# Half of the large pairs of a split-float32 product by Strassen's seven half products

### What is the reference?

```python
x, adj         # float32: x is 4096 x 512, adj is 4096 x 4096
weight, bias   # 512 x 512, 512
support = x @ weight
output  = adj @ support + bias
h       = x + output
result  = (h - mean(h)) / sqrt(var(h) + 1e-5)      # over the 512 features of each row
```

### Which lines change?

The pairs are of two kinds, in the order SWSWSWWSWWSS. S is a pair as before. In a W pair, block 0 and block 1 are the two halves of the contraction, the features and the rows are halved too, and the 2 x 2 product of halves is done with seven half products (Strassen, in the form with shared sums) in place of eight: 7 half products x 2 feature blocks x 3 split products = 42 matmuls of 256 columns. For that VectorE forms eight quarter-size sums out of the raw operands (four instructions of 512 columns or less, and one more of 512), and the splits are of 6 raw quarters (1,536 columns) and 8 summed ones (2,048 columns); the sums of a W pair are split after the raw part of the pair that follows. Four of the seven products are gathered over all W pairs in the `acc` banks of PSUM, and three in `agg`; they are joined by one ScalarE copy and four VectorE instructions of 512 columns while the last pairs run, and one addition for each feature block joins them to `agg`. `hi` and `lo` are rings of 44 quarters (11 blocks). The last two pairs are multiplied one after the other, only the last one feature block by feature block. Weight, bias, the rows for the residual and the identity are loaded behind all operands, and GpSimd's addition of the bias waits for the split weight. The first row tile's products with `weight` are in another order.

```diff
 OPENING = 2 * KB
 SINGLES = 4 * KB
+SEVEN = "SWSWSWWSWWSS"
+KINDS = "O" * OPENING + "s" * (SINGLES - OPENING) + SEVEN
 PIECES = [(b, b + 1) for b in range(SINGLES)] + [(b, b + KB) for b in range(SINGLES, BLOCKS, KB)]
+COLUMNS = {"O": 4, "s": 4, "S": 8, "W": 14}
+X, ADJ = 0, 1
 RAW_BLOCKS = 12
-PART_BLOCKS = 8
-END_PIECES = 2
-X, ADJ = 0, 1
-MAIN_PIECES = len(PIECES) - END_PIECES
-WEIGHT_AFTER = 12
-RESIDUAL_AFTER = 15
+PART_QUARTERS = 44
+BLOCK_QUARTERS = 4
+SUMS = 8
+LAST_PIECE = len(PIECES) - 1
+LAST_MAIN = LAST_PIECE - 1
 WARM_COLUMNS = 256
 WARM_UP = 20
 PAIR = FEATURES + ROWS
-assert END_PIECES * KB <= PART_BLOCKS and SINGLES <= PART_BLOCKS and FBLOCKS == TILES
+SEVEN_ORDER = [(0, X, 1), (0, X, 0), (0, ADJ, 0), (1, X, 0), (1, ADJ, 0), (1, X, 1), (1, ADJ, 1), (0, ADJ, 1)]
+SEVENTHS = [i for i, kind in enumerate(KINDS) if kind == "W"]
+LAST_SEVEN = SEVENTHS[-1]
+assert len(KINDS) == len(PIECES) and FBLOCKS == TILES == 2 * KB and FEATURES == ROWS
+assert KINDS[LAST_PIECE] == KINDS[LAST_MAIN] == "S"
...
+def homes():
+
+    taken, found, first = [], [], 0
+    for kind in KINDS:
+        if first + COLUMNS[kind] > PART_QUARTERS:
+            first = 0
+        behind = first + COLUMNS[kind]
+        older = [i for i, (a, z) in enumerate(taken) if a < behind and first < z]
+        taken.append((first, behind))
+        found.append((first, max(older) if older else None))
+        first = behind
+    return found
...
+HOMES = homes()
+IDLE = next(q for q in range(PART_QUARTERS - SUMS + 1)
+            if all(q + SUMS <= HOMES[i][0] or HOMES[i][0] + COLUMNS["S"] <= q for i in (LAST_MAIN, LAST_PIECE)))
...
-        raw = sb("raw", [P, RAW_BLOCKS, 2, FEATURES])
-        hi = sb("hi", [P, PART_BLOCKS, 2, FEATURES], FP32R)
-        lo = sb("lo", [P, PART_BLOCKS, 2, FEATURES], FP32R)
+        raw = sb("raw", [P, RAW_BLOCKS * BLOCK_QUARTERS, HALF])
+        hi = sb("hi", [P, PART_QUARTERS * HALF], FP32R)
+        lo = sb("lo", [P, PART_QUARTERS * HALF], FP32R)
+        sums = sb("sums", [P, 2, SUMS, HALF])
...
-        agg_hi = sb("agg_hi", [P, FBLOCKS, ROWS], FP32R)
-        agg_lo = sb("agg_lo", [P, FBLOCKS, ROWS], FP32R)
...
-        y = sb("y", [P, TILES, FEATURES])
-        normal = sb("normal", [P, TILES, FEATURES])
...
+        agg_hi = hi[:, IDLE * HALF:(IDLE + SUMS) * HALF].rearrange("p (f c) -> p f c", f=FBLOCKS)
+        agg_lo = lo[:, IDLE * HALF:(IDLE + SUMS) * HALF].rearrange("p (f c) -> p f c", f=FBLOCKS)
+        y = sums[:, 0].rearrange("p (t h) c -> p t (h c)", h=2)
+        normal = sums[:, 1].rearrange("p (t h) c -> p t (h c)", h=2)
+        joined = w_raw
+        part_products = acc[:].rearrange("p m (f c) -> p m f c", f=2)
...
+                    if KINDS[before] == "W":
+                        sp.wait_ge(crossed_ready, SEVENTHS.index(before) + 1)
...
-                if i == WEIGHT_AFTER - 2:
-                    sp.dma_start(w_raw[:], weight_blocks).then_inc(weight_landed, DMA)
-                if i == WEIGHT_AFTER:
-                    sp.dma_start(bias_all[:], bias.unsqueeze(0).to_broadcast([P, FEATURES])).then_inc(bias_landed, DMA)
-                    sp.dma_start(residual[:], x_tiles).then_inc(rows_landed, DMA)
-                    sp.dma_start(eye_raw[:], identity).then_inc(eye_landed, DMA)
+                    sp.dma_start(raw_piece(i), double_blocks[:, i - SINGLES]).then_inc(landed[i], DMA)
+            sp.dma_start(w_raw[:], weight_blocks).then_inc(weight_landed, DMA)
+            sp.dma_start(bias_all[:], bias.unsqueeze(0).to_broadcast([P, FEATURES])).then_inc(bias_landed, DMA)
+            sp.dma_start(residual[:], x_tiles).then_inc(rows_landed, DMA)
+            sp.dma_start(eye_raw[:], identity).then_inc(eye_landed, DMA)
...
+            pool.wait_ge(w_lo_ready, 1)
             pool.wait_ge(bias_landed, DMA)
...
+                    if HOMES[i][1] is not None:
+
+                        act.wait_ge(pieces_multiplied, HOMES[i][1] + 1)
+                    if kind == "W":
+                        nc.scalar.activation(quarters(hi, i, 0, 6), raw_quarters(i, 1, 7), ACT.Copy).then_inc(hi_ready, 1)
+                    else:
+                        nc.scalar.activation(quarters(hi, i, 0, COLUMNS[kind]), raw_piece(i), ACT.Copy).then_inc(hi_ready, 1)
+                if KINDS[i - 1] == "W":
+
+                    w = SEVENTHS.index(i - 1)
+                    act.wait_ge(differences_ready, w + 1)
+                    act.wait_ge(edges_ready, 2 * w + 2)
+                    act.wait_ge(corners_ready, w + 1)
+                    act.wait_ge(crossed_ready, w + 1)
+                    nc.scalar.activation(quarters(hi, i - 1, 6, 14), sums[:, w % 2], ACT.Copy).then_inc(sums_hi_ready, 1)
+
+            act.wait_ge(weight_landed, DMA)
+            nc.scalar.activation(w_hi[:], w_raw[:], ACT.Copy).then_inc(w_hi_ready, 1)
+            act.wait_ge(eye_landed, DMA)
+            nc.scalar.activation(eye[:], eye_raw[:], ACT.Copy).then_inc(eye_ready, 1)
+
+            act.wait_ge(w_lo_ready, 1)
+            act.wait_ge(part_products_complete, 1)
+            nc.scalar.activation(joined[:, 0:2, 0:HALF], part_products[:, 0], ACT.Copy).then_inc(first_product_copied, 1)
 
             for f in range(FBLOCKS):
-                act.wait_ge(agg_complete, f + 1)
-                nc.scalar.activation(agg_hi[:, f], agg[:, f], ACT.Copy).then_inc(agg_hi_ready, 1)
+                act.wait_ge(joined_added, f + 1)
+                nc.scalar.activation(agg_hi[:, f], joined[:, f], ACT.Copy).then_inc(agg_hi_ready, 1)
+
+            act.wait_ge(residual_ready, TILES)
+            nc.scalar.activation(residual_hi[:], residual[:, LAST, HALF:FEATURES], ACT.Copy).then_inc(residual_hi_ready, 1)
...
+                elif kind == "W":
+
+                    w = SEVENTHS.index(i)
+                    s = sums[:, w % 2]
+                    if w > 1:
+                        dve.wait_ge(sums_lo_ready, w - 1)
+                    dve.wait_ge(landed[i], DMA)
+                    nc.vector.tensor_tensor(s[:, 0:2], raw_quarters(i, 0, 3, 2), raw_quarters(i, 1, 8, 6),
+                                            ALU.subtract).then_inc(differences_ready, 1)
+                    nc.vector.tensor_tensor(s[:, 2:3], raw_quarters(i, 0, 1), raw_quarters(i, 5, 6),
+                                            ALU.add).then_inc(edges_ready, 1)
+                    nc.vector.tensor_tensor(s[:, 3:4], raw_quarters(i, 6, 7), raw_quarters(i, 7, 8),
+                                            ALU.subtract).then_inc(edges_ready, 1)
+                    dve.wait_ge(differences_ready, w + 1)
+                    nc.vector.tensor_tensor(s[:, 4:6], raw_quarters(i, 5, 7), s[:, 0:2], ALU.add).then_inc(corners_ready, 1)
+                    dve.wait_ge(hi_ready, i - OPENING + 1)
+                    low(quarters(lo, i, 0, 6), raw_quarters(i, 1, 7), quarters(hi, i, 0, 6)).then_inc(lo_ready, 1)
+                    dve.wait_ge(corners_ready, w + 1)
+                    nc.vector.tensor_tensor(s[:, 6:8], raw_quarters(i, 3, 5), s[:, 4:6],
+                                            ALU.subtract).then_inc(crossed_ready, 1)
                 else:
                     dve.wait_ge(hi_ready, i - OPENING + 1)
-                    nc.vector.tensor_tensor(lo[:, part], raw[:, source], hi[:, part].bitcast(FP32),
-                                            ALU.subtract).then_inc(lo_ready, 1)
-                if i == WEIGHT_AFTER:
-                    dve.wait_ge(w_hi_ready, 1)
-                    nc.vector.tensor_tensor(w_lo[:], w_raw[:], w_hi[:].bitcast(FP32), ALU.subtract).then_inc(w_lo_ready, 1)
-                if i == RESIDUAL_AFTER:
-                    dve.wait_ge(residual_hi_ready, 1)
-                    nc.vector.tensor_tensor(residual_lo[:], residual[:, LAST, HALF:FEATURES],
-                                            residual_hi[:].bitcast(FP32), ALU.subtract).then_inc(residual_lo_ready, 1)
-
-            for f in range(FBLOCKS):
-                dve.wait_ge(agg_hi_ready, f + 1)
-                nc.vector.tensor_tensor(agg_lo[:, f], agg[:, f], agg_hi[:, f].bitcast(FP32),
-                                        ALU.subtract).then_inc(agg_lo_ready, 1)
+                    low(quarters(lo, i, 0, COLUMNS[kind]), raw_piece(i),
+                        quarters(hi, i, 0, COLUMNS[kind])).then_inc(lo_ready, 1)
+                if KINDS[i - 1] == "W":
+                    w = SEVENTHS.index(i - 1)
+                    dve.wait_ge(sums_hi_ready, w + 1)
+                    low(quarters(lo, i - 1, 6, 14), sums[:, w % 2], quarters(hi, i - 1, 6, 14)).then_inc(sums_lo_ready, 1)
+
+            dve.wait_ge(w_hi_ready, 1)
+            low(w_lo[:], w_raw[:], w_hi[:]).then_inc(w_lo_ready, 1)
+
+            upper, lower = joined[:, 0:2], joined[:, 2:4]
+            left_half, right_half = slice(0, HALF), slice(HALF, FEATURES)
+            dve.wait_ge(part_products_complete, 1)
+            dve.wait_ge(first_product_copied, 1)
```

(211 more changed lines are left out.)

10 lines of the change are left out of this document (removed).

### What did one profiled run look like?

One profiled execution on the slowest core, in us unless ns is written; L12 is line 12 of the kernel. 1 busy time (PEld: TensorE's weight loads), 2 busy tenths in 40 slices (PEclk: granted clock), 3 DMA queues, 4 the chain that ended last, 5 costly groups with the idle time before them and its releaser, 6 DMA issues.

```text
span 110.9 us, 1304 instructions; the slowest of 8 cores (110.0 to 110.9 us)
## 1 busy us (share of the span) xinstructions
PE 103.7 (94%) x466; PEld 85.4 (77%) x466; DVE 53.2 (48%) x68; ACT 39.5 (36%) x37; POOL 5.4 (5%) x8
## 2 busy tenths in 40 slices
PE   6997999999999999999999999999999999999900
PEld 4775888888888888888888888888888888888900
DVE  0417948447560887056688080707000222267970
ACT  5222177165606570246870606060000222213350
POOL 0000000000000003950000000000000000000000
PEclk9999999999999999999999999999999999999997
DMA  2989999999999999999999700000000000000225
GB/s 48 191 276 345 315 312 307 343 378 324 335 346 289 144 322 359 322 340 366 343 325 340 260 15 0 0 6 0 0 0 0 0 0 0 0 0 6 95 95 189
DMA packets 5382, 20.33 MB, mean 183 GB/s; under 512 B 512, under 2 KB 640, under 8 KB 3840
## 3 DMA queue, kind: packets, MB, share of 16 engines
q1 hardware_dynamic: 5376, 20.25, 56.8%
HBM read 19.20 MB, written 1.05 MB: 183 GB/s over the span
## 4 chain that ended last, share of the span: by engine, by line
PE 86%; DMA 6%; DVE 2%; issue 1%; SPq 1%; DVEq 0%
PE agg L377 23%; PE agg L378 23%; PE agg L379 23%; DMA raw<-operands 6%; PE acc L377 3%; PE acc L379 3%; PE acc L378 3%; PE agg L398 3%; PE agg L401 2%; PE agg L404 2%; SPq L177 1%; DVE normal L368 0%; DVE hi L264 0%; DVE std L326 0%; SPq L178 0%
## 5 line engine op out<-in xcount | busy, mean ns | idle before, releaser
L273 DVE TENSOR_TENSOR lo<-raw,hi 128x2048 fp32r<-128x2048 f32 (+1 forms) x16 | 32.5, 2029 | 28.1 <-ACT hi L224 28.0
L377 PE MATMUL agg<-hi 128*128 128x512 f32 x112 | 43.6, 389 | 0.0
L378 PE MATMUL agg<-lo,hi 128*128 128x512 f32 x112 | 43.6, 389 | 0.0
L379 PE MATMUL agg<-hi,lo 128*128 128x512 f32 x112 | 43.6, 389 | 0.0
L224 ACT ACTIVATE hi<-raw 128x2048 fp32r<-128x2048 f32 (+1 forms) x16 | 27.3, 1704 | 33.3 <-DMA raw<-operands 22.1
L379 PEld LDWEIGHTS agg<-hi,lo 128*128 128x128 f32 x112 | 21.0, 188 | 4.4
L377 PEld LDWEIGHTS agg<-hi 128*128 128x128 f32 x112 | 21.0, 188 | 4.4
L378 PEld LDWEIGHTS agg<-lo,hi 128*128 128x128 f32 x112 | 21.0, 188 | 4.3
L285 DVE TENSOR_TENSOR agg_lo<-agg,agg_hi 128x512 fp32r<-128x512 f32 x4 | 2.8, 692 | 16.1 <-ACT agg_hi L239 16.1
L239 ACT ACTIVATE agg_hi<-agg 128x512 fp32r<-128x512 f32 x4 | 2.4, 599 | 18.0 <-PE agg L379 18.0
L206 POOL TENSOR_TENSOR residual<-residual,bias_all 128x512 f32<-128x512 f32 x4 | 5.2, 1324 | 42.8 <-DMA residual<-x_rows 42.8
(11 more groups left out here) (42 smaller groups left out, 51.8 us busy)
## 6 DMA issues: line engine op xcount, KB each, us to landing
raw<-operands SPq DMA_DIRECT2D x12, 1024.0 KB, 19.7
raw<-operands SPq DMA_DIRECT2D x8, 256.0 KB, 6.7
raw<-operands SPq DMA_DIRECT2D x4, 512.0 KB, 10.2
w_raw<-weight SPq DMA_DIRECT2D x1, 1024.0 KB, 20.1
residual<-x_rows SPq DMA_DIRECT2D x1, 1024.0 KB, 24.5
out<-normal SPq DMA_DIRECT2D x4, 256.0 KB, 2.1
bias_all<-bias SPq DMA_DIRECT2D x1, 256.0 KB, 22.6
eye_raw<-identity SPq DMA_DIRECT2D x1, 64.0 KB, 22.2
```

What stands on the lines that cost most here:

```text
L273: nc.vector.tensor_tensor(lo[:, part], raw[:, source], hi[:, part].bitcast(FP32), ALU.subtract).then_inc(lo_ready, 1)
L377: nc.tensor.matmul(target, left_hi, right_hi, start=start, stop=False)
L378: nc.tensor.matmul(target, left_hi, right_lo, start=False, stop=False)
L379: return nc.tensor.matmul(target, left_lo, right_hi, start=False, stop=stop)
```

### How fast was the old version?

| | before |
|---|---|
| median of 3 runs | 112.62 us (112.43 to 115.87) |
| the profiled execution | 112.44 us, span 110.9 us |
| span of the 8 cores | 110.0 to 110.9 us |
| granted TensorE clock, cores 0 to 7 | 0.984 to 0.998 of full speed |
| TensorE busy | 103.7 us (94%) |
| VectorE busy | 53.2 us (48%) |
| ScalarE busy | 39.5 us (36%) |
| chain that ended last | TensorE 86%, DMA 6%, VectorE 2% |

### Did it help?

The kernel now needs 1.2% less time.

| | before | after |
|---|---|---|
| median of 11 runs | 113.05 us | 111.66 us |
| ratio of after to before, 95% interval | | 0.9879 [0.984, 0.9918] |
| the profiled execution, its span | 112.44 us, 110.9 us | 111.47 us, 109.9 us |
| TensorE busy, matmuls | 103.7 us, x466 | 102.2 us, x574 |
| VectorE busy, instructions | 53.2 us, x68 | 82.7 us, x112 |

The account below looks back on a forecast made before the run. The prediction took TensorE to bound the kernel: 112.5 us, minus 2.8 for six W pairs, plus 0.3 allowed for stalls (0.2) and the first tile (0.1), gives 110.0 us, range 109.2 to 112.0.

Parts of the forecast that it names:

- TensorE bounds the kernel, and the sum is one of matmul starts: From the opening to the last product TensorE never waits; 512-column matmuls take 0.227 us each, 256-column ones 0.118 us.
- Six W pairs save 2.8 us: In the pairs on TensorE: a W pair takes 4.97 us against 5.44 for an S pair, 0.47 us saved each.
- VectorE's load: VectorE's work in the pairs: about 6.9 us per W pair, 2.3 per S pair; over the twelve 55 us against 62.
- a lateness of up to 0.8 us at the fourth last pair: Where two W pairs stand together again, VectorE's split of the sums may come up to 0.8 us late.
- allowed 0.2 us: Allowance in the sum for TensorE stalls in the pairs: 0.2 us.
- VectorE's lead at the first W pair: VectorE splits the first pair at 23.70 us, TensorE reaches it near 28.8; first W's sums ready about when wanted.
- The first tile hides nearly all of the added step: At the first row tile, reordered products hide nearly all of the 0.69 us step per feature block; 0.1 us allowed.
- The weight loaded last costs nothing: Loading the weight behind all operands costs nothing, since it lands long before it is used.
- the joining fits under the last pair: Joining the seven products at the end of the pairs is hidden under the last pair.
- The strongest way to the other side: In the W pairs, VectorE misses each sums' split by half a microsecond; six stalls eat the saving, giving 112.8 us.
- the faster by over 2%: Outcome for the whole kernel's time: over 2% faster than before, given a chance of 0.62.

### Why was the prediction right in kind and wrong in size?

**The main cause of the measured outcome.** A W pair, with seven half products, has 12.5% fewer columns than an S pair, which is multiplied as before (42 x 256 against 24 x 512). But it has 18 more matmuls, and each matmul costs about 13 ns beside its columns: with every matmul of the pairs halved and nothing else changed, 288 more of them took TensorE 3.86 us more (the kernel 116.37 us against 112.38). A W pair takes 5.03 us instead of 5.44, so six of them, with the slower first steps of the S pairs behind, give 2.33 us. Of that 0.51 us went in one wait in the last W pair and 0.25 us at the first two row tiles: 1.57 us are left on TensorE, and 1.4 us (0.9 to 1.8) were measured.

**TensorE bounds the kernel, and the sum is one of matmul starts: right.** With TensorE's steps and its waits alone the trace closes to 0.01 us: 76.40 us before and 74.83 after, from the first pair to the last matmul, on the five cores that have no wait in the first W pair.

**Six W pairs save 2.8 us: this step failed, and is the largest mis-sized term; it was 2.33.** The prediction priced a half-width matmul at 0.118 us, the mean of 25 steps in the last row tile. In the pairs it is 0.120 us, also in the kernel that only multiplied its pairs in halves (5.76 us a pair). The 1.6 ns look like nothing, but there are 252 of these matmuls: 0.4 us. The remaining 0.1 us is the S pairs behind W pairs, 5.47 us instead of 5.44.

The price of 0.120 us already stood in the trace of before. The 25 steps are of two kinds, as these rows of the same core show:

```profile
102.50 0.28 PE L379 MATMUL acc<-w_hi,agg_lo 128*128 128x256 f32 x1
...
103.58 0.28 PE L379 MATMUL acc<-w_hi,agg_lo 128*128 128x256 f32 x1
103.70 0.28 PE L429 MATMUL agg<-residual_hi,eye 128*128 128x256 f32 x1
...
105.23 0.28 PE L379 MATMUL agg<-w_hi,agg_lo 128*128 128x256 f32 x1
```

Nine steps from 102.50 to 103.58 us are 0.120 us each; thirteen from 103.70 to 105.23 us are 0.118. Why the last ones are shorter is not shown, and their mean is not the price of the pairs.

**VectorE's load: the price was a little high, and the danger was put down to the wrong cause.** The prediction took 6.9 us of VectorE's time for a W pair. Back to back, a W pair and an S pair together took 44.70 - 36.13 = 8.6 us on core 4, so about 6.4 for the W pair. It reckoned a lateness of up to 0.8 us at the fourth last pair, from VectorE's time alone, and allowed 0.2 us. The wait that all cores have is one pair later and costs 0.51 us, with VectorE idle for 1.33 us shortly before it. It came about because the next pair's high part waited for room in the ring of split operands, and the last sums' split stood behind it in both queues. With those sums split first, the wait was gone and nothing took its place; with VectorE's extra work left out altogether, the time on TensorE was the same to 0.02 us. So a sum over VectorE's durations could not have found this wait; following which older pair holds each place of the ring would have pointed at it.

**VectorE's lead at the first W pair: right that it is tight.** The forecast had the first sums ready about when wanted. Five cores lost nothing there and one less than 0.1 us; on two, VectorE began the pairs later (at 25.07 and 24.97 us, against 23.69 to 24.24) and TensorE lost 0.7 to 0.8 us. It did little to this execution's time, since a core without that wait had a span of 109.8 us against the 109.9 us of the slowest.

**The first tile hides nearly all of the added step: 0.1 us allowed, 0.25 measured.** The added step is the joining's addition of 0.69 us ahead of each feature block's split. ScalarE's last split ends 1.69 us after the row tile's first matmul, where it ended 0.86 us after it before, and the weight loads that need the last high and low parts start about 0.1 us after their splits end, in every core and every kernel with a W pair. So the new order hides most of the added step and not its end. With a single W pair, where this cost stands nearly alone against the gain, TensorE took 0.14 us less than before.

**The weight loaded last costs nothing, and the joining fits under the last pair: right**, by the same kernel with one W pair. Its TensorE time is explained by the W pair and the first tiles alone, and its ratio is 0.9984 [0.9954, 1.0014].

**The strongest way to the other side, six late sums and 112.8 us, did not happen.** One was late on all cores; a second was late by 0.7 to 0.8 us on two cores and by less than 0.1 us on a third.

**The sum.** Forecast: 2.8 - 0.3 = 2.5 us less. On TensorE it was 2.33 - 0.51 - 0.25 = 1.57 us less: about 0.5 us of the difference is the price of the W pairs and the S pairs behind them, 0.3 the wait, 0.15 the first tiles. The measured 1.4 us (0.9 to 1.8) agrees with that. The stated 110.0 us also stood on a start of 112.5 us, the few runs known then; the median over 11 runs was 113.05 us, so 0.55 us of the 1.66 us between 110.0 and 111.66 is the starting point. The time of 111.66 us lies inside the range of 109.2 to 112.0 us, but the saving was little more than half of the one that was added up, and the faster by over 2% that was thought most likely did not come.

The Trainium skill, page "TensorE: Matmul & The Clock Gate", section "Back-to-back issue gap", gives about N/2.4 + 2.5 ns for a matmul of N columns at full clock, taken by itself. For long streams that also load weights it gives about 131 ns for 512 columns, and says that the formula is too low for few columns. This trace fits neither figure: it shows 226.7 ns for 512 columns and 120.0 ns for 256, which is (226.7 - 120.0) / 256 = 0.417 ns a column and 13.3 ns for each matmul. By the page's formula an estimate for a W pair would be 42 x 109 ns = 4.6 us; the measured 5.03 us decides.

### What carries over to other kernels?

Trading columns for matmuls pays only the columns minus a fixed price for each matmul: here 13 ns, so 12.5% fewer columns became 7.5% less time in a pair. When an instruction occurs hundreds of times, read its steps one by one before taking a mean, since two kinds of step may hide in it: with 252 of them, a nanosecond is a quarter of a microsecond. Before adding work that may come "after the next piece's", follow who owns the ring slot of that next piece: a queue in order hands its wait on to everything behind it.

### What did the runs show of the hardware?

- The step of a half-width matmul isn't quite one number. In the pairs, of the changed kernel as of the halved one, it is 0.120 us; in the last row tile of the kernel before nine steps are 0.120 us each and the last thirteen (105.23 - 103.70) / 13 = 0.118 us. What makes the difference was not tried.
- A wait costs TensorE slightly more than its length: the step after the late one was 0.19 us instead of 0.12 in the last W pair. And the first steps of 512 columns behind half-width ones are longer, 0.23 us and above for the first five, 0.03 us in all.
- VectorE at 82.7 us busy instead of 58.3, with ScalarE at 48.4 instead of 40.3, left the matmul step beside it unchanged at 0.120 us.
